# GpSimd's order in a head's slot: maxima first, normalisation second, adjacency and statistics last

### Which function is being tuned?

```python
h = relu(layernorm(x))                                   # statistics 1, y1
agg = (adj @ h) / max(adj.sum(-1), 1e-6)
x = x + relu(concat([h, agg]) @ W.T)                     # x1
h = relu(layernorm(x))                                   # statistics 2, y2
q, k, v = (split_heads(h @ Wi.T + bi) for i in "qkv")
scores = (q @ k.T) * 32**-0.5 * (adj + adj)
attn = softmax(scores)                                   # exp(s - max) / sum
x = x + merge_heads(attn @ v) @ Wo.T + bo
```

### Which lines change?

In each slot of GpSimd's stream, `negative_maxima(i, g)` and then `normalised_attention(i, g - 2)` are issued at the head of the slot. The rounding of the adjacency (`at_hi`, slot 3), the inverse deviation of the second norm (`var2`, `rstd2`, slot 4) and the remainder of the adjacency (`at_lo`, slot 5) stood ahead of these two and now stand behind them. No operation is added or removed, and no other engine's stream is touched.

```diff
             def iteration(i):
                 for g in range(H):
+                    if head_there(i, g):
+                        negative_maxima(i, g)
+                    if head_there(i, g - 2):
+                        normalised_attention(i, g - 2)
                     if g == 3 and there(i, 3):
                         m = shifted(i, 3)
...
                         gp.tensor_tensor(at[1][:, :, :], adjt_sb[m[1] % 2][:, :, :], at[0][:, :, :].bitcast(F32),
                                          ALU.subtract).then_inc(s_at_lo, 1)
-                    if head_there(i, g - 2):
-                        normalised_attention(i, g - 2)
-                    if head_there(i, g):
-                        negative_maxima(i, g)
                     if g == 1 and there(i):
                         m = i
```

### Where does the old version spend its time?

One profiled execution on the slowest core, in us unless ns is written; L12 is line 12 of the kernel. 1 busy time (PEld: TensorE's weight loads), 2 busy tenths in 40 slices (PEclk: granted clock), 3 DMA queues, 4 the chain that ended last, 5 costly groups with the idle time before them and its releaser, 6 DMA issues.

```text
span 631.6 us, 21369 instructions
## 1 busy us (share of the span) xinstructions
PE 608.5 (96%) x5554; PEld 555.4 (88%) x5554; DVE 556.8 (88%) x2149; ACT 542.3 (86%) x1606; POOL 461.0 (73%) x1000
## 2 busy tenths in 40 slices
PE   7779999999999999999999999999999999999975
PEld 6778999999999999999999999999999999999764
DVE  5789999999998999999999999999999999998763
ACT  3349998989998898999888899988889988888995
POOL 3358778787778787777878777887877787876673
PEclk9999999999999999999999999999999999999999
DMA  5375565655666665566565555656555555654520
GB/s 183 89 197 142 155 168 149 184 134 148 154 158 166 158 165 132 148 164 163 149 175 152 135 145 166 169 147 173 152 135 155 158 166 158 177 151 117 127 75 35
DMA packets 50997, 94.30 MB, mean 149 GB/s; under 512 B 9233, under 2 KB 9234, under 8 KB 50962
## 3 DMA queue, kind: packets, MB, share of 16 engines
q1 hardware_dynamic: 50962, 93.89, 56.0%
HBM read 26.74 MB, written 8.39 MB: 56 GB/s over the span
## 4 chain that ended last, share of the span: by engine, by line
PE 88%; DVE 4%; issue 3%; ACT 3%; POOL 2%; POOLq 0%; DMA 0%; DVEq 0%; ACTq 0%; SPq 0%
PE ps_front L314 48%; PE ps_t L323 17%; PE ps_s L341 10%; PE ps_ctx L362 9%; PE ps_front L323 4%; ACT probs L504 2%; DVE masked L632 1%; POOL rstd L828 1%; DVE y L619 0%; DVE stats L603 0%; POOL attn L803 0%; DVE kq L763 0%; DVE l_sum L670 0%; ACT attn_t L514 0%; DVE out_sb L660 0%
## 5 line engine op out<-in xcount | busy, mean ns | idle before, releaser
L803 POOL TENSOR_SCALAR attn<-probs,inv_sum 128x256 f32<-128x256 f32 x512 | 255.8, 512 | 109.8 <-DVE inv_sum L642 41.8
L504 ACT ACTIVATE probs<-masked,neg_max 128x256 f32<-128x256 f32 x512 | 256.7, 507 | 52.9 <-POOL neg_max L793 51.5
L632 DVE CUSTOM_DVE_ANT_0 masked<-ps_s,mask 128x256 f32<-128x256 f32 x512 | 193.9, 416 | 24.3 <-PE ps_s L341 13.1
L323 PE MATMUL ps_t<-ident,attn 128*128 128x128 f32 x1024 | 155.8, 274 | 7.1 <-ACT attn_t L514 5.3
L514 ACT ACTIVATE attn_t<-ps_t 128x512 f32<-128x512 f32 x256 | 151.3, 591 | 0.5 <-PE ps_t L323 0.5
L323 PEld LDWEIGHTS ps_t<-ident,attn 128*128 128x128 f32 x1024 | 116.6, 140 | 21.9 <-issue 13.4
L341 PE MATMUL ps_s<-kq_stack 96*128 96x256 f32 x512 | 119.0, 314 | 0.0
L504 ACT ACTIVATION_READ_ACCUMULATOR probs<-masked,neg_max 128x1 f32 x512 | 99.9, 195 | 0.0
L341 PEld LDWEIGHTS ps_s<-kq_stack 96*128 96x128 f32 x512 | 77.7, 191 | 12.9 <-DVE row_max L632 12.3
L314 PE MATMUL ps_front<-w_hi,h1t_hi 128*128 128x256 f32 x256 | 74.6, 291 | 1.0 <-DVE h1t_lo L647 0.9
L314 PE MATMUL ps_front<-h2t_hi,w_hi 128*128 128x256 f32 x256 | 72.1, 281 | 1.7 <-DVE h2t_lo L728 1.7
(11 more groups left out here) (75 smaller groups left out, 1519.0 us busy)
## 6 DMA issues: line engine op xcount, KB each, us to landing
kq_stack<-kq SPq DMA_DIRECT2D x384, 128.0 KB, 2.7
x_sb<-x SPq DMA_DIRECT2D x32, 256.0 KB, 2.8
adjt_sb<-adjt SPq DMA_DIRECT2D x32, 256.0 KB, 4.3
adjq_sb<-adjq SPq DMA_DIRECT2D x32, 256.0 KB, 2.9
mask<-adjq_sb SPq DMA_DIRECT2D x32, 256.0 KB, 2.3
out<-out_sb SPq DMA_DIRECT2D x32, 256.0 KB, 2.8
w_raw<-w SPq DMA_DIRECT2D x2, 256.0 KB, 3.5
w_raw<-wq SPq DMA_DIRECT2D x1, 256.0 KB, 5.4
```

Source lines behind the costliest of these rows:

```text
L323: last = nc.tensor.transpose(dst[:, f, t * P:t * P + P], src[:, t, f * P:f * P + P], ident[:, :])
L504: last = nc.scalar.activation(probs[p][:, t, :], masked[p][:, t, :], ACT.Exp, bias=neg_max[:, p, t:t + 1], scale=SCALE2, accum_out=row_sum ...
L632: last = v.tensor_tensor_reduce(out=masked[p][:, t, :], in0=ps_s[p][:, t, :], in1=mask[m][:, t, :], scale=1.0, scalar=LOWEST, op0=ALU.mult ...
L803: last = gp.tensor_scalar(attn[p][:, t, :], probs[p][:, t, :], inv_sum[:, p, t:t + 1], 0.0, ALU.mult, ALU.add)
```

### What were the times without the change?

| what | value |
|---|---|
| median of 3 runs (range) | 635.02 us (634.85 to 635.38) |
| profiled execution, its time / its span | 633.49 us / 631.6 us |
| TensorE matmul busy | 608.5 us (96%) |
| VectorE busy | 556.8 us (88%) |
| ScalarE busy | 542.3 us (86%) |
| GpSimd busy | 461.0 us (73%) |
| chain that ended last, share of TensorE | 88% |
| ScalarE's exponentials waiting for `neg_max`, in total | 51.5 us, 108 times |
| GpSimd's normalisation waiting for `inv_sum`, in total | 41.8 us, 38 times |
| granted TensorE clock | 1.0 |

### Faster or slower?

The kernel now needs 9.2% more time.

The changed kernel takes 693.29 us (median of 6 runs, 691.15 to 694.6) against 635.2 us for the kernel before: a ratio of 1.0919, 95% interval 1.0898 to 1.094, so 9.2% slower. The span of the profiled execution grew from 631.6 to 691.1 us.

A forecast was written before the change was run, and what follows sets the result against it. The prediction took TensorE to bound the kernel. It summed 635 us before, plus 53 us of TensorE waiting over 32 batches, less 3 us credit, to 685 us, with 668 to 698 us for 8 times in 10.

The forecast's parts named there:

- What bounds the kernel: TensorE, busy 96% of the span and holding 88% of the chain; the change costs only what TensorE waits.
- VectorE's wait of about 2.2 us: VectorE, before `y2`: waits in series 0.19 (maxima), 0.97 (normalisation), 0.31 (to `rstd2`'s start) and 0.71 us (`rstd2`) per batch.
- The transposes of `y2` come 1.25 us later: On TensorE: they began 0.94 us after `y2` ended, so the 2.2 us delay moves them 1.25 us.
- Another 0.4 us at the scores of head 6: On TensorE: these scores need head 5's maxima, slack 0.55 us; loss there about 1.65 us, the transposes' delay included.
- A credit of 3 us for earlier maxima: ScalarE's exponentials, which waited 51.5 us for maxima, get them earlier and some small TensorE waits vanish: 3 us off.
- 1.65 us: TensorE's predicted loss per batch from the 2.2 us delay less 0.55 us slack; 53 us over 32 batches.
- The way to the other side: VectorE's slack and earlier exponentials hide the stall, TensorE regains half its 23 us idle: 623 us; chance of faster 0.03.

### Why was the prediction right, and where steps of it were off?

The main cause, as measured: in the changed kernel VectorE stands still 2.35 us in every batch (75.2 us in all, 2.8 us before), directly behind the masked scores of head 4, because `y2`, the output of the second layer norm, needs the inverse deviation `rstd2`, and GpSimd now makes `rstd2` only after the negated maxima of that same head 4 and the normalisation of head 2. With the statistics (the two operations that make `rstd2`) alone put back at the head of the slot, the changed kernel took 645.6 instead of 693.3 us. With the maxima and the normalisation exchanged and nothing else moved, the kernel took 637.2 us against 635.8 us. So the place of these two small operations, 0.22 and 0.70 us, makes 48 of the 58 us.

**What bounds the kernel.** The prediction said that the change costs only what it makes TensorE wait. That held: 1.71 us of waiting per batch in the two places named below, of a batch that grew by 1.84 us.

**VectorE's wait of about 2.2 us, summed from GpSimd's durations.** Measured 2.44 us in the median batch; the rest of the difference is hand-overs, such as 0.2 us from the last maximum to the start of its negation. But `y2` itself became 0.34 us shorter, as GpSimd stands idle while it runs, so its end came 2.11 us later. Two errors of opposite sign nearly cancelled, and the prediction had neither: that 2.2 us is so near to 2.11 us is luck.

**The transposes of `y2` come 1.25 us later.** Measured 1.27 us lost. The 0.94 us between the end of `y2` and its transposes, which the prediction counted as slack, shrank to 0.06 us (317.02 to 317.08).

**Another 0.4 us at the scores of head 6, because they need the maxima of head 5.** This step was wrong. In one batch of the changed kernel these scores start at 317.49 on the trace's clock, before the maxima of head 5 end at 317.77. The code says the same: there are two score buffers, and the scores of head g wait only for the masked scores of head g-2. The 0.44 us were lost further on. The product that makes the queries waits for `h2t_lo`, the last operand of that product that VectorE makes from `y2`, which comes after the stall like everything else on VectorE; before, the product began 0.41 us after `h2t_lo` ended (312.27 to 312.68), and this slack is used up. The size of the step was right by luck, as its place and its cause were not.

**A credit of 3 us for earlier maxima.** It did not appear. The exponentials waited 51.5 us for the maxima before; in the changed kernel they wait 1.0 us for the maxima and 69.6 us for the normalisation, which frees their buffer. With the exchange alone this wait is 62.8 us at nearly the old time, so it is neither a gain nor the loss.

With the measured 1.84 us per batch in place of 1.65 us, and no credit, the sum comes to 694 us instead of 685 us; 693.3 us were measured. Of the 1.84 us, 0.13 us lie outside the two places and were not traced.

**The way to the other side**, that VectorE's slack and the earlier exponentials hide the stall, did not come about. Six orders of GpSimd's stream were timed, the changed kernel among them. They absorb 0.15 to 0.5 us per batch of what is added to the time from the end of head 4's masked scores to the end of `y2`, not 2 us. The reason for the width of this band is argued, not shown: in the four orders with the maxima ahead of the normalisation VectorE waits 7.2 to 8.5 us in all for GpSimd's `x1_biased` (the first layer's output with the output bias added), and they absorb 0.15 to 0.33 us; in the two with the normalisation first that wait is 0.2 us, and they absorb 0.43 and 0.49 us.

### What carries over to other kernels?

Before moving an operation back in a helper engine's stream, ask what the operations it now stands behind wait for. Here a 1 us job with ready inputs was put behind one that waits for the very instruction which its consumer follows directly, and work that had overlapped became a round trip between two engines. Then look at what runs beside the consumer once the helper is free: with normalisation first and maxima second as before, and the statistics moved behind both, the kernel took 696.6 us while the adjacency's remainder `at_lo` ran beside `y2`, and 667.8 us with `at_lo` moved away as well, VectorE's wait being the same 1.8 us.

### What did the runs show of the hardware?

The same pair of `y2` operations on VectorE (128 x 512 values, from SBUF to SBUF) took 0.73 us with GpSimd idle, 1.07 us beside GpSimd's normalisation, and 1.67 us beside its subtraction `at_lo` of 1.27 us. VectorE's masked scores, which read PSUM and the mask, kept their mean of 416 to 417 ns in the kernels before and after. With `at_lo` beside `y2` the longest single one of the `y2` operations took 1353 ns, against a median of 410 ns over all of them: one of the pair is held up, not both stretched.

The Trainium skill, page "SBUF — State Buffer", section "Who interferes with whom", says that VectorE and GpSimd share one pair of SBUF ports, that VectorE's `tensor_scalar` can need it in a two-port mode, and that whoever issues first keeps it for the whole instruction. The trace agrees: `at_lo` started at 319.01 and `y2` at 319.08, and the pair ended 0.47 us after `at_lo`, at 320.75, while `at_lo` with its 1.27 us was no longer than the 1.28 us that it takes in the changed kernel, away from `y2`. In which mode of VectorE `y2` ran, no run here shows.
